# Causal attention layer: the next batch's projections in quarters, placed later, and the row statistics one tile a block

## What was changed

For batches 1 to 3 a projection now covers 256 columns, so that each side has four of them instead of two. Those of q stand at blocks 8 to 11 of gr 0, those of k at blocks 4 to 7 of gr 1. The splits of q move to blocks 0 to 3 of gr 1, those of k to blocks 8 to 11 of gr 1. Batch 0 keeps its halves. `halves_of` gives one slice of all columns for every batch, so the splits stay as they were in size. The statistics of batch b - 1 leave `out` and stand in gr 3 of batch b, one bn_stats a block and the bn_aggr of the tile before it, straight into `g.MV` without the copy; those of the last batch stay behind its output.

```diff
+    def parts_of(b):
+        width = CHUNK if b == 0 else CHUNK // 2
+        return [(c, width) for c in range(0, SEQ, width)]
+
+    def projected(b, side, i):
+        return sum(2 * len(parts_of(k)) for k in range(b)) + side * len(parts_of(b)) + i + 1
+
+    def halves_of(b):
+        return [slice(0, CHUNK), slice(CHUNK, SEQ)] if False else [slice(0, SEQ)]
+
+    def pieces_made(b, side, h):
+        return sum(2 * len(halves_of(k)) for k in range(b)) + side * len(halves_of(b)) + h + 1
...
-            for h in range(2):
-                project(0, side, h, n)
+            for i in range(len(parts_of(0))):
+                project(0, side, i, n)
...
+                if gr == NG - 1 and b:
+                    row_stats(b - 1, bi)
                 if b + 1 < BATCH:
                     if gr == 0 and bi == 1:
                         turn_x(b + 1, n)
                         n += 1
                     for side in range(2):
-                        if gr == side and bi in (4, 6):
-                            project(b + 1, side, bi // 2 - 2, n)
+                        if gr == side and bi - (8, 4)[side] in range(4):
+                            project(b + 1, side, bi - (8, 4)[side], n)
                             n += 1
-                        if gr == side and bi in (7, 8, 9, 10):
-                            split(b + 1, side, bi - 7)
+                        if gr == 1 and bi - (0, 8)[side] in range(4):
+                            split(b + 1, side, bi - (0, 8)[side])
...
# TensorE
-                def project(b, side, h, n):
+                def project(b, side, i, n):
+                    c, width = parts_of(b)[i]
...
-                    for i in range(2):
-                        last = nc.tensor.matmul(slot(n)[:, i, :], w[:, 2 * side + i, :], xt[:, h * CHUNK:h * CHUNK + CHUNK], start=True, stop=True)
+                    for swapped in range(2):
+                        last = nc.tensor.matmul(slot(n)[:, swapped, 0:width], w[:, 2 * side + swapped, :], xt[:, c:c + width], start=True, stop=True)
...
# VectorE
-                    for i in range(2):
-                        last = nc.vector.scalar_tensor_tensor(rot[:, i], slot(n)[:, i, :], bcol[:, 2 * side + i:2 * side + i + 1], cs[:, i, tt], ALU.add, ALU.mult)
+                    for swapped in range(2):
+                        last = nc.vector.scalar_tensor_tensor(rot[:, swapped, 0:width], slot(n)[:, swapped, 0:width], bcol[:, 2 * side + swapped:2 * side + swapped + 1],
+                                                              cs[:, swapped, c:c + width], ALU.add, ALU.mult)
                     last.then_inc(slot_free[n % 2], 1)
                     dve.wait_ge(slot_free[n % 2], n // 2 + 1)
...
-                    nc.vector.tensor_tensor(full[:, tt], rot[:, 0], rot[:, 1], ALU.add).then_inc(full_ready, 1)
+                    nc.vector.tensor_tensor(full[:, c:c + width], rot[:, 0, 0:width], rot[:, 1, 0:width], ALU.add).then_inc(full_ready, 1)
...
                     dve.sem_inc(slot_free[n % 2], 1)
-                    for k in range(TB):
-                        last = nc.vector.bn_stats(raw[:, k, :], g.X[:, b * TB + k, :])
-                    ch.link(last)
-                    for k in range(TB):
-                        last = nc.vector.bn_aggr(mv8[:, k, :], raw[:, k, :])
-                    ch.link(last)
-                    ch.link(nc.vector.tensor_copy(g.MV[:, b * TB:b * TB + TB, :], mv8[:]))
+                    if b == BATCH - 1:
+                        for k in range(TB + 1):
+                            row_stats(b, k)
+
+                def row_stats(b, k):
+                    if k < TB:
+                        nc.vector.bn_stats(raw[:, k, :], g.X[:, b * TB + k, :]).then_inc(stats_made, 1)
+                    if 1 <= k <= TB:
+                        dve.wait_ge(stats_made, b * TB + k)
+                        nc.vector.bn_aggr(g.MV[:, b * TB + k - 1, :], raw[:, k - 1, :])
```

More of the change, by code:

```diff
@@ L1217, in walk @@
     def walk(turn_x=idle, project=idle, split=idle, values=idle, turn_bias=idle, stack=idle, top=idle, join=idle, lower=idle,
-             scores=idle, products=idle, copy_y=idle, gather_y=idle, turn_y=idle, out=idle):
+             scores=idle, products=idle, copy_y=idle, gather_y=idle, turn_y=idle, out=idle, row_stats=idle):
         n = 1
@@ L1326, in causal_layer @@
         oT = s.sb("oT", [P, SEQ])[:]
-        raw, mv8 = s.sb("raw", [P, TB, 6]), s.sb("mv8", [P, TB, 2])
+        raw, stats_made = s.sb("raw", [P, TB, 6]), s.sem("stats_made")
         table_sb = s.sb("table", [33, H])
@@ L1393, in split @@
                         k, ready = made[part]
-                        sp.wait_ge(ready, b * 2 + side + 1)
+                        sp.wait_ge(ready, pieces_made(b, side, len(halves_of(b)) - 1))
                         to = dram_pieces[1][b % 2, :, k] if side else dram_pieces[0][b % 2, k]
@@ L1474, in split @@
                     k = b * 2 + side
[L1475 to L1482, removed]
+                    if part == 0 and k:
+                        act.wait_ge(pieces_stored[1 - side], (k + 1) // 2 * NP * 16)
+                    for h, cols in enumerate(halves_of(b)):
+                        if part == 0:
+                            act.wait_ge(full_ready, projected(b, side, (h + 1) * len(parts_of(b)) // len(halves_of(b)) - 1))
+                            nc.scalar.activation(piece[:, 0, cols], full[:, cols], ACT.Copy).then_inc(piece1, 1)
+                        if part == 2:
+                            act.wait_ge(rest1, pieces_made(b, side, h))
+                            nc.scalar.activation(piece[:, 1, cols], full[:, cols], ACT.Copy).then_inc(piece2, 1)
                 def values(b, n):
@@ L1674, in turn_x, with project @@
                         nc.vector.tensor_copy(bv_wide[:], bv_col.to_broadcast([P, P])).then_inc(bv_spread, 1)
-                def project(b, side, h, n):
-                    k = b * 4 + side * 2 + h
-                    tt = slice(h * CHUNK, h * CHUNK + CHUNK)
+                def project(b, side, i, n):
+                    c, width = parts_of(b)[i]
                     dve.wait_ge(slot_filled, n + 1)
-                    if k == 0:
+                    if b == 0 and side == 0 and i == 0:
                         dve.wait_ge(cs_loaded, 16)
-                    for i in range(2):
-                        last = nc.vector.scalar_tensor_tensor(rot[:, i], slot(n)[:, i, :], bcol[:, 2 * side + i:2 * side + i + 1], cs[:, i, tt], ALU.add, ALU.mult)
+                    for swapped in range(2):
+                        last = nc.vector.scalar_tensor_tensor(rot[:, swapped, 0:width], slot(n)[:, swapped, 0:width], bcol[:, 2 * side + swapped:2 * side + swapped + 1],
+                                                              cs[:, swapped, c:c + width], ALU.add, ALU.mult)
@@ L1684, in project @@
                     last.then_inc(slot_free[n % 2], 1)
                     dve.wait_ge(slot_free[n % 2], n // 2 + 1)
-                    if h == 0 and k:
-                        dve.wait_ge(piece3, k // 2)
-                    nc.vector.tensor_tensor(full[:, tt], rot[:, 0], rot[:, 1], ALU.add).then_inc(full_ready, 1)
-                    dve.wait_ge(full_ready, k + 1)
+                    if i == 0 and (b or side):
+                        dve.wait_ge(piece3, pieces_made(b, side, 0) - 1)
+                    nc.vector.tensor_tensor(full[:, c:c + width], rot[:, 0, 0:width], rot[:, 1, 0:width], ALU.add).then_inc(full_ready, 1)
@@ L1691, in split @@
+                    dve.wait_ge(full_ready, projected(b, side, i))
                 def split(b, side, part):
[L1692 to L1699, removed]
+                    for h, cols in enumerate(halves_of(b)):
+                        if part == 1:
+                            dve.wait_ge(piece1, pieces_made(b, side, h))
+                            nc.vector.tensor_tensor(full[:, cols], full[:, cols], piece[:, 0, cols], ALU.subtract).then_inc(rest1, 1)
+                        if part == 3:
+                            dve.wait_ge(piece2, pieces_made(b, side, h))
+                            dve.wait_ge(rest1, pieces_made(b, side, h))
+                            nc.vector.tensor_tensor(piece[:, 2, cols], full[:, cols], piece[:, 1, cols], ALU.subtract).then_inc(piece3, 1)
@@ L1779, in out @@
                     dve.sem_inc(slot_free[n % 2], 1)
-                    for k in range(TB):
-                        last = nc.vector.bn_stats(raw[:, k, :], g.X[:, b * TB + k, :])
-                    ch.link(last)
-                    for k in range(TB):
-                        last = nc.vector.bn_aggr(mv8[:, k, :], raw[:, k, :])
-                    ch.link(last)
-                    ch.link(nc.vector.tensor_copy(g.MV[:, b * TB:b * TB + TB, :], mv8[:]))
-                walk(turn_x=turn_x, project=project, split=split, top=top, values=values, turn_bias=turn_bias, join=join, lower=lower, scores=scores, gather_y=gather_y, out=out)
+                    if b == BATCH - 1:
```

(2 more changed lines are left out.)

## The program it belongs to

```python
def _L1_attn_a_ref(x, Wq, bq, Wk, bk, Wv, bv, Wp, bp, rel_bias_table):
    ...
    q = heads(x @ Wq + bq)
    k = heads(x @ Wk + bk)
    v = heads(x @ Wv + bv)
    ...
    q = q * cos + rotate_half(q) * sin
    k = k * cos + rotate_half(k) * sin
    ...
    att = jnp.einsum('bhid,bhjd->bhij', q, k) + bias[None]
    att = att * (1.0 / math.sqrt(D))
    att = jnp.where(causal[None, None], att, -jnp.inf)
    att = jax.nn.softmax(att, axis=-1)
    y = jnp.einsum('bhij,bhjd->bhid', att, v)
    y = y.transpose(0, 2, 1, 3).reshape(B, T, C)
    return y @ Wp + bp
...
    x = x + _L1_attn_a_ref(_layernorm(x, axis=-1), ...)
    x = x + _L1_ffn_ref(_layernorm(x, axis=-1), ...)
```

## Baseline

| | |
|---|---|
| median of 3 runs | 2600.99 us (2596.11 to 2611.18) |
| profiled execution, its own time | 2604.17 us |
| its span | 2602.4 us |
| mean granted TensorE clock | 0.908 |
| PE, DVE, ACT busy over the span | 82%, 68%, 57% |
| longest group of the causal layer | exponentials of ACT, L1503, 768 of them, 341.3 us |
| first and last `gather_y` on DVE (16 in all) | 889.0 and 1503.4 us |

### Profiler output for the unedited kernel

One profiled execution on the slowest core, in us unless ns is written; L12 is line 12 of the kernel. 1 busy time (PEld: TensorE's weight loads), 2 busy tenths in 40 slices (PEclk: granted clock), 3 DMA queues, 4 the chain that ended last, 5 costly groups with the idle time before them and its releaser, 6 DMA issues. The chain is left out here.

```text
span 2602.4 us, 79111 instructions
## 1 busy us (share of the span) xinstructions
PE 2144.9 (82%) x30448; PEld 1546.2 (59%) x30448; DVE 1766.4 (68%) x5714; ACT 1483.0 (57%) x3712; POOL 1057.2 (41%) x1032
## 2 busy tenths in 40 slices
PE   6499948599936898898998959578998888888696
PEld 3299925299922343333343339567777777777486
DVE  6733357633357887887788643579999999999632
ACT  5466644466632564554555636367666666666364
POOL 2067644067642001000000016457766666666264
PEclk7699969699966999999899969799999999999898
DMA  4011120011144120201110011211111111111113
GB/s 134 33 45 49 48 74 1 35 47 49 46 150 134 32 51 20 59 23 44 38 38 20 2 38 47 86 48 53 53 53 53 48 53 48 50 50 44 42 44 94
DMA packets 76023, 134.94 MB, mean 52 GB/s; under 512 B 17225, under 2 KB 32264, under 8 KB 73224
## 3 DMA queue, kind: packets, MB, share of 16 engines
q1 hardware_dynamic: 62080, 102.07, 12.7%
q0 software_dynamic: 13568, 27.81, 3.7%
q10 hardware_dynamic: 8, 0.00, 0.0%
HBM read 65.19 MB, written 32.79 MB: 38 GB/s over the span
## 5 line engine op out<-in xcount | busy, mean ns | idle before, releaser
L1503 ACT ACTIVATE ca_pt<-ca_ps 128x512 f32<-128x512 f32 (+3 forms) x768 | 341.3, 491 | 315.6 <-PE ca_ps L1607 141.8
L733 PE MATMUL ffn_ps<-ffn_xst,ffn_up_w 128*128 128x128 f32 x3392 | 420.7, 278 | 0.2 <-issue 0.2
L733 PEld LDWEIGHTS ffn_ps<-ffn_xst,ffn_up_w 128*128 128x128 f32 x3392 | 402.8, 195 | 1.2 <-issue 1.2
L856 DVE TENSOR_TENSOR ffn_hid<-ffn_sg,ffn_ps 128x512 f32<-128x512 f32 x212 | 145.7, 687 | 356.0 <-PE ffn_ps L733 352.0
L575 POOL DMA_INDIRECT ffn_xs<-ffn_x,ffn_token_at x212 | 205.3, 968 | 229.2 <-DVE ffn_token_at L839 131.8
L580 POOL DMA_INDIRECT ffn_y<-ffn_ys,ffn_result_at x212 | 208.7, 985 | 149.7 <-DVE ffn_ys L862 142.4
L1603 PE MATMUL ca_ps<-ca_stacks 75*128 75x512 bf16 (+3 forms) x768 | 240.2, 335 | 22.5 <-ACT ca_pt L1503 16.7
L1581 PE MATMUL ca_ps<-ca_stacks 72*128 72x512 bf16 (+3 forms) x768 | 219.9, 349 | 43.6 <-DVE ca_m_near L1729 30.9
L1728 DVE TENSOR_REDUCE ca_m_far<-ca_ps 128x1 f32<-128x128 f32 (+5 forms) x384 | 236.4, 616 | 25.2 <-PE ca_ps L1581 23.8
L1936 POOL TENSOR_TENSOR im_pt_e<-im_pt,im_own 128x512 f32<-128x512 f32 x128 | 162.8, 1272 | 156.9 <-DVE im_pt L2195 155.9
L543 POOL MEMSET ffn_gate_wide<- 128x32 f32 x4 | 0.5, 125 | 531.9 <-POOLq L42 531.9
(11 more groups left out here) (336 smaller groups left out, 4806.3 us busy)
## 6 DMA issues: line engine op xcount, KB each, us to landing
im_mates<-im_t SPq DMA_DIRECT2D x256, 128.0 KB
ffn_got<-ffn_y SPq DMA_DIRECT2D x48, 256.0 KB, 5.4
ca_stacks<-scratch_q_piece SPq DMA_DIRECT2D x16, 576.0 KB
ca_stacks<-scratch_k_piece SPq DMA_DIRECT2D x48, 192.0 KB
ffn_x<-ffn_xn SPq DMA_DIRECT2D x32, 256.0 KB, 2.0
w_w<-in_L_ffn_experts_w_dram SPq DMA_DIRECT2D x2, 2048.0 KB, 12.5
ffn_xs<-ffn_x,ffn_token_at POOLq DMA_INDIRECT x212, 2.6
ffn_y<-ffn_ys,ffn_result_at POOLq DMA_INDIRECT x212, 2.3
```

The lines of the kernel that those rows point to most:

```text
L733: last = nc.tensor.matmul(ps[:, bank, j * P:j * P + P], up_w[:, n % WS, first + j * P:first + j * P + P], xst[:, n % 2, :], start=True, st ...
L1503: nc.scalar.activation(pt[:, i % 8, lo - c0:hi - c0], ps[:, tile_bank(i), lo - c0:hi - c0], ACT.Exp, scale=SCALE).then_inc(p_ready, 1)
```

## Timing with the edit

The edit cost 1.7% of the run time.

The changed kernel took 2645.5 us (median of 10 runs, 2629.84 to 2664.06) against 2604.9 us for the kernel before (10 runs, 2592.75 to 2611.18). The ratio is 1.017, with a 95% interval of 1.0139 to 1.02.

The account below looks back on a forecast made before the run. PE was taken as the fullest engine where the causal layer prepares the next batch. 8.7 + 4.5 - 3.6 + 3 - 1.5 = 11.1 us off 2601 gave about 2590 us, expected between 2578 and 2602.

Parts of the forecast that it names:

- Statistics out of the first step, 8.7 us saved less 3.6 us given back in the last step: Causal layer, three batches: PE's 2.9 us wait goes each time; half of 2.3 us added DVE work, 1.2 us, returns each time.
- Perhaps 1.5 us of slow clock each: Projection behind the first step's statistics pause, three times: without the pause PE's clock stays higher, gaining 4.5 us.
- The later end of the split leaves the loads most of a step, so I charge nothing: Loads of the next stacks, behind the later splits: they still have most of a step, so cost 0 us.
- Quarters, 3 us of better overlap less 1.5 us of overhead: Projections in quarters: better overlap gains 1 us a batch; four more short groups per engine cost about 0.5 us a batch.
- The other side, 2606 us: Later blocks: added DVE work falls fully on PE's slot waits, clock gives nothing back; 2606 us; slower was given 0.06.

## Review

### Why the prediction was wrong

The measured outcome has one main cause, and it is not work that the change adds: **TensorE stood longer at half clock** (1.2 instead of 2.4 GHz). Each run lists its span and its mean granted clock; span times clock estimates its length at full clock, and what is left is what half clock cost. For the kernel before the mean of 40 runs is 2357.0 us at full clock and 242.3 us for half clock, for the change the mean of ten runs is 2359.2 and 286.0 us. So 43.7 of the 45.8 us more are the clock (by the medians of ten runs each the loss is 40.6 us).

The traces show where. The causal layer works one batch and one group of heads after the other in steps of 12 blocks. Its 15 steps from its first `gather_y` to its last took 614.4 and 613.9 us before, and 642.2 us in the change's second trace, 28 us more; PE's time at half clock in them rose from 41 to 116 us. Half of the 75 us more is 37.5 us, and 9.5 us by which the steps became shorter otherwise come off that. The memory layer, two layers behind, whose instructions did not change, took 742.8 and 735.1 us before and 751.2 us after, 12 us more, and its time at half clock rose from 27 to 51 us, half of which is again 12 us. Some 5 us more lie ahead of the first of the 15 steps (it began at 889.0 and 893.7 us before, at 896.1 us after). The change's first trace has 651.0 and 764.0 us for the two stretches. In 11 traces the memory layer took 726.3 to 742.8 us in the four whose kernels had no instructions added ahead of it, and 747.5 to 764.0 us in the seven that had.

What made the clock fall for longer is shown in part only. It goes up with the new places and with the quarters, each by itself, as said below. But the old kernel with 24 matmuls of one column and 36 copies of one column put behind the causal layer, and nothing else, took 2627.7 us, a ratio of 1.0126, and 15 us of that are clock as well. And in the gr 2 steps (the third of a batch) of the first three batches, which hold the same work in both kernels, half clock took 6.8 and 3.4 us together in the two traces before and 50.9 and 24.9 us in the two after; a part of this began in the waits at the end of gr 1, the rest is not explained.

**Statistics out of the first step, 8.7 us saved less 3.6 us given back in the last step: right in its mechanism, and on the low side.** The wait of 2.9 us in front of the maxima products is gone. With the statistics moved alone, the steps less half of their time at half clock went from 594.0 to 583.8 us, which is 10.2 us less where the two terms make 5.1. The time hardly followed (2597.5 us, a ratio of 0.9986, 0.997 to 1.0003): over ten runs that kernel is 9.1 us shorter at full clock, and half clock costs 5.0 us more.

**"Perhaps 1.5 us of slow clock each", 4.5 us gained: this is the step that failed.** The prediction read the clock of 0.84 behind the statistics as a cost of that pause alone, and took it that one long pause less gives clock back. In its place the runs show 43.7 us of clock lost. Even with the statistics moved alone the clock gave nothing back but cost some 5 us. What PE does behind a pause counts as well. In the first step of the layer both kernels pause 0.64 us at block 4 and fall to half clock; before, a projection of 512 columns followed and the clock was back after 3.4 us; after, with the projection moved to block 8, PE stayed at half clock for 17.1 us, busy without a gap. One run tests this: the change with 13 discarded projections of 512 columns added on PE behind such pauses. The steps less the half-clock share grew by 34 us of pure work, the time at half clock in them fell from 129.7 and 115.8 us to 61.3, and the kernel took 2645.3 us, the same as the change's 2645.5. It is a tendency and no rule: of the stays at half clock that began in block 4 or 5 of a step, 23 of 26 lasted 3.4 us where 512 columns of projection stood at block 4, and 32 of 67 where no projection did.

The Trainium skill, "TensorE: Matmul & The Clock Gate", section "HAM oscillation — how this bites in real kernels", reckons the cost of a throttled time as that time x (1 - 1.2/2.4), a half of it. This case agrees: the steps in the two traces of the change differ by 8.8 us in length and by 13.9 us at half clock, and with a half taken off they come out at 586.2 and 584.3 us. In the ten runs of the change the spans lie between 2627.9 and 2662.4 us, and span times clock between 2353.2 and 2365.1 us.

**"The later end of the split leaves the loads most of a step, so I charge nothing": wrong about what the new places cost.** No wait of PE above 0.2 us names the loads of the pieces; one new wait for a DMA came, for the lowered maxima at the first block of the last batch, 1.74 and 1.45 us against at most 0.85 us for that load before. But the prediction looked at the DMA and not at the blocks that the splits moved into. The third piece of q (1.22 us of DVE) now stands ahead of the four row maxima of block 4 in gr 1, and PE waits 1.78 us for them instead of 0.64. In k's split DVE's first subtraction (1.21 us) delays the scores' bias and with it the exponentials, and PE waits 1.15 us; ACT's copy of the second piece (1.05 us) makes it wait 0.71 us. Behind the wait of 1.78 us the clock stayed at half for 3.4 to 6.8 us in the three gr 1 steps of one trace of the change, and for 3.4, 3.4 and 20.5 us in the other; behind the waits in k's split for 6.8 to 10.2 us in the first. With halves of 512 columns at the new places, and so the same waits, the kernel took 2617.2 us, 20 us above the one with halves at the old places (both with the statistics moved); by the means of ten runs each, 13.5 us of the difference are clock.

**Quarters, 3 us of better overlap less 1.5 us of overhead: no gain came of it, and the price was mis-sized.** DVE's wait in front of a part of q's projection shrank from 3.15 and 2.91 us to 0.00 to 0.28 us, but that was no time of PE's: less half of the half-clock time, the steps took 583.8 us with the statistics moved alone and 586.7 us with the quarters added at the old places. That kernel took 2624.3 us, 27 us above the halves there, and 17.6 us of it are clock. This may be the number of instructions and not the width: the old kernel with as many near-empty instructions added to its projections as the quarters add took 2642.7 us, 39 us more, with 1.4 us more in the steps at full clock. What the width costs by itself, if anything, is not separated.

**The other side, 2606 us,** was set by DVE work that falls fully on PE's waits while the clock gives nothing back. The waits did grow, but by tenths to one microsecond each; that the clock could get worse was left out of the bound, and so it was 40 us too low.

Open are how a few dozen near-empty instructions lower the clock in the steps and in a later layer, and whether they do it by their number or by a shift in time; the loss of the change may in part be the same effect. The half-clock time of the steps is 41 us in both traces of the kernel before, but differs by 14 us between those of the change, and single stays come and go between them, so one trace of a step says little; the medians and the sums over all runs carry the argument.

### What to carry to other kernels

When PE is the fullest engine and pauses often, read the granted clock step by step before moving dense work away from a pause: with the projection moved away from the first step's pause, PE stood at half clock there for 17.1 instead of 3.4 us, worth more than any wait that the change removed. Multiply each run's span by its mean granted clock: that parts the loss into work and clock for all runs at once, without a trace. Place a small helper of DVE or ACT by the block that it lands in, not by its own length: 1.2 us ahead of the busiest block made PE's pause there 1.78 us long instead of 0.64. And when a change adds instructions, measure the kernel before with as many near-empty ones; here that control alone cost 1.3 to 1.6%, more than the forecast gain of 0.4%.

### What the runs showed of the hardware

- PE can be busy without a gap and stay at half clock. It did so for 17.1 us (8.00 us busy out of 8.00 in each of two stretches, at granted clocks of 0.50 and 0.54; the stay ended inside the second), with bf16 products of 72 and 75 rows, of bias products, and of f32 products whose stationary side has 9 columns. A projection of f32 with 128 rows and 512 columns went with a stay of 3.4 us or none in all 13 places where it was added. In the other kernels it did so mostly: three such stays were longer (6.8, 10.2 and 10.2 us), one of them in the kernel before.
- Behind a pause of 0.64 us the clock fell in some steps and not in others of the same form.
- 24 near-empty matmuls and 36 near-empty copies behind one layer made the whole kernel 1.26% slower (2627.7 us, interval 1.01 to 1.52%). By the means of all runs 15.0 us of that are the clock and 11.1 us are not. In its one trace the memory layer took 748.2 us, against 726.3 to 742.8 us in four traces without added instructions.
